# A recurrent layer's state split four and four rows between its two halves, with reordered semaphore waits and moved matmuls

## What was changed

The halves become four and four rows. On TensorE the matmul that adds the decayed first half (L1267) waits first for the outer product and then for the decayed state, where it was the other way round. In the tail, ScalarE's and TensorE's pairs of waits are put in the other order too. One matmul of the feed-forward part goes from place 10 of a turn to place 9. Matmuls whose result is not read (`stand_in`) are added: six at place 0 of turns 1 and 2, and five at place 9 of the last two turns.

```diff
--- before.py
+++ after.py
@@ -16,7 +16,7 @@
     N = 32
     IG = P // (B * NB)
     NI = N // IG
-    ROWS = (3, 5)
+    ROWS = (4, 4)
     KQ = NB * N + N + NB
     CH = P // B
     NC = T // CH
@@ -635,8 +635,10 @@
                     act.wait_ge(outer_ready[1], (c - 1) * CH)
                 nc.scalar.activation(kn_bank[c % 2], kn_ring[:, :, :], ACT.Copy).then_inc(kn_banked, 1)
 
-            def norm_apply(n, dst, src, ready, c):
+            def norm_apply(n, dst, src, ready, c, free=None, count=0):
                 act.wait_ge(shift_ready[n], c + 1)
+                if free is not None:
+                    act.wait_ge(free, count)
                 nc.scalar.activation(dst, src, ACT.Identity, bias=shift[:, n:n + 1], scale=crs[:, n:n + 1]
                                      ).then_inc(ready, 1)
 
@@ -729,8 +731,11 @@
                 nc.scalar.activation(sq_th[:, :, :].rearrange("p t i -> p (t i)"), tile_of(bank, 0), ACT.Tanh, scale=0.5)
                 nc.scalar.activation(tile_of(bank, 1), tile_of(bank, 0), ACT.Square).then_inc(sq_a_ready, 1)
 
-            def copy_x1nT(c):
+            def copy_x1nT(c, last=False):
                 act.wait_ge(x1nT_psum, c + 1)
+                if last:
+                    act.wait_ge(gate_psum, c)
+                    act.wait_ge(up_psum, c)
                 nc.scalar.activation(x1nT[:, :], psT, ACT.Copy).then_inc(x1nT_ready, 1)
 
             def gate(c):
@@ -747,8 +752,10 @@
                 nc.scalar.activation(up[:, :, :].rearrange("p m t -> p (m t)"), PS[:, UP_BANK.get(c, SQ), :], ACT.Copy
                                      ).then_inc(up_ready, 1)
 
-            def gelu(dst, psum, ready, c):
+            def gelu(dst, psum, ready, c, used=None):
                 act.wait_ge(psum, c + 1)
+                if used is not None:
+                    act.wait_ge(used, c)
                 nc.scalar.activation(dst[:, :, :].rearrange("p m t -> p (m t)"), PS[:, GATE_BANK.get(c, F), :], ACT.Gelu
                                      ).then_inc(ready, 1)
 
@@ -760,32 +767,26 @@
                     nc.scalar.dma_start(bo_own[own, :, b], bo[own]).then_inc(bo_spread, 16)
 
             def y_norm_last(c):
-                act.wait_ge(x1_ready, c)
-                norm_apply(NORM_Y, yn[:, :], tile_of(Y_BANK[c], 0), yn_ready, c)
+                norm_apply(NORM_Y, yn[:, :], tile_of(Y_BANK[c], 0), yn_ready, c, x1_ready, c)
 
             def x1_norm_last(c):
-                act.wait_ge(x1nT_psum, c)
-                norm_apply(NORM_X1, x1n[:, :], x1[:, c % X1R], x1n_ready, c)
+                norm_apply(NORM_X1, x1n[:, :], x1[:, c % X1R], x1n_ready, c, x1nT_psum, c)
 
             def copy_x1nT_last(c):
-                act.wait_ge(gate_psum, c)
-                act.wait_ge(up_psum, c)
-                copy_x1nT(c)
+                copy_x1nT(c, True)
 
             def gelu1_last(c):
-                act.wait_ge(h2_psum, c)
-                gelu(g1, h1_psum, g1_ready, c)
+                gelu(g1, h1_psum, g1_ready, c, h2_psum)
 
             def gelu2_last(c):
-                act.wait_ge(o_psum, c)
-                gelu(g2, h2_psum, g2_ready, c)
+                gelu(g2, h2_psum, g2_ready, c, o_psum)
 
             def o_norm_last(c):
-                act.wait_ge(o_staged, c)
                 if c < NC - 1:
-                    norm_apply(NORM_O, on[:, :], tile_of(DOWN_BANK[c], 0), on_ready, c)
+                    norm_apply(NORM_O, on[:, :], tile_of(DOWN_BANK[c], 0), on_ready, c, o_staged, c)
                 else:
                     act.wait_ge(shift_ready[NORM_IN], NC + 1)
+                    act.wait_ge(o_staged, c)
                     nc.scalar.activation(on[:, :], tile_of(DOWN_BANK[c], 0), ACT.Identity, bias=shift[:, NORM_IN:NORM_IN + 1],
                                          scale=crs[:, NORM_IN:NORM_IN + 1]).then_inc(on_ready, 1)
 
@@ -1262,8 +1263,9 @@
         def _(pe):
             def add_decayed(g):
 
+
+                pe.wait_ge(outer_ready[0], g + 1)
                 pe.wait_ge(bS_ready[0], g + 1)
-                pe.wait_ge(outer_ready[0], g + 1)
                 nc.tensor.matmul(PS[:, A, 0:ROWS[0] * N], ident[:, :], bS[:, HALF[0]].rearrange("p i j -> p (i j)"), start=False,
                                  stop=True, skip_group_check=True).then_inc(pre_ready[0], 1)
 
@@ -1408,21 +1410,26 @@
                                  ).then_inc(vb_psum, 1)
 
             SUM_Q_AT = {0: (0, 3), 1: (3, 8), 2: (8, 13), 3: (13, 18), 4: (18, 22), 5: (22, 26), 6: (26, 29), 7: (29, 32)}
-            H1_AT = {6: (0, 3), 7: (3, 6), 8: (6, 11), 9: (11, 14), 10: (14, 16)}
+            H1_AT = {6: (0, 3), 7: (3, 6), 8: (6, 11), 9: (11, 15), 10: (15, 16)}
             H2_AT = {11: (0, 6), 12: (6, 11), 13: (11, 16)}
             PROJECT_AT = {13: (0, 1), 14: (1, 4), 15: (4, 8)}
 
 
 
-            STAND_IN_AT = {-1: (15,), 0: range(CH), 1: range(6, 16), 2: range(6, 14), 3: (10,)}
+
+            STAND_IN_AT = {-1: (15,), 0: range(CH), 1: range(6, 16), 2: range(6, 14), 3: (10,), NC - 2: (9,), NC - 1: (9,)}
 
             def stand_in(n, k):
                 bank = F
                 if k == 3:
                     bank = SQ
                     pe.wait_ge(bo_ready, 2 * k)
+                elif k >= NC - 2:
+                    bank = Z
+                    pe.wait_ge(yn_ready, k - 1)
+                    pe.wait_ge(r_staged, NC)
                 for i in range(n):
-                    nc.tensor.matmul(tile_of(bank, i % MH), ident[:, :], ident[:, :], start=True, stop=True, skip_group_check=True)
+                    nc.tensor.matmul(tile_of(bank, 3 if k >= NC - 2 else i % MH), ident[:, :], ident[:, :], start=True, stop=True, skip_group_check=True)
 
             def pe_between(p, k):
                 if p == 4:
@@ -1432,6 +1439,9 @@
                         turn_r(k + 1)
                     if real(k + 2):
                         transpose_xn(k + 2)
+                if k in (1, 2) and p == 0:
+
+                    stand_in(6, 1)
                 if real(k - 1) and p in SUM_Q_AT:
                     sum_q(k - 1, *SUM_Q_AT[p])
                 if real(k + 2):
@@ -1494,7 +1504,7 @@
                     last.then_inc(psum, 1)
 
             def hidden1_last(c, n0, n1):
-                hidden_last(h1, u, u_ready, h1_psum, c, n0, n1)
+                hidden_last(h1, u, (u_ready[1], u_ready[0]), h1_psum, c, n0, n1)
 
             def hidden2_last(c, n0, n1):
                 hidden_last(h2, g1, (g1_ready,), h2_psum, c, n0, n1)
```

## The computation

```python
def step(S, inp):
    ...
    retrieved = jnp.einsum('bnij,bnj->bni', S, kn)
    delta = v_t - retrieved
    outer = delta[..., :, None] * kn[..., None, :]
    S_upd = jnp.tanh(beta_t[..., None] * S + outer)
    w = uw[..., None, None]
    S_new = (1.0 - w) * S + w * S_upd
    Sq = jnp.einsum('bnij,bj->bni', S_new, q_t)
    ...
x = x + _layernorm(attn(_layernorm(x)))
x = x + _layernorm(ffn(_layernorm(x)))
```

## The kernel as it stood

| what | value |
|---|---|
| time, median of 3 runs | 1265.05 us (1262.69 to 1265.13) |
| profiled execution's own time | 1264.94 us |
| its span in the trace | 1263.1 us |
| VectorE (DVE) busy | 1204.3 us, 95% of the span |
| GpSimd (POOL) busy | 1001.7 us, 79% |
| TensorE (PE) matmuls busy | 949.7 us, 75% |
| ScalarE (ACT) busy | 861.4 us, 68% |
| chain of work that ended last | DVE 85%, issue 8%, PE 4% |
| granted TensorE clock, mean | 0.995 |

### One profiled run, no edit

One profiled execution on the slowest core, in us unless ns is written; L12 is line 12 of the kernel. 1 busy time (PEld: TensorE's weight loads), 2 busy tenths in 40 slices (PEclk: granted clock), 3 DMA queues, 4 the chain that ended last, 5 costly groups with the idle time before them and its releaser, 6 DMA issues.

```text
span 1263.1 us, 28684 instructions
## 1 busy us (share of the span) xinstructions
PE 949.7 (75%) x7122; PEld 846.5 (67%) x7122; DVE 1204.3 (95%) x6183; ACT 861.4 (68%) x2792; POOL 1001.7 (79%) x2107
## 2 busy tenths in 40 slices
PE   5677777777777777777777777777777777777787
PEld 4576666666666666666666666666666666666687
DVE  5999999999999999999999999999999999999961
ACT  4676677777777777777777777777777777776642
POOL 3789888888888888888888888888888888877752
PEclk9999999999999999999999999999999999999999
DMA  2411111111111101111110111110111111011000
GB/s 66 152 34 30 33 35 35 20 21 37 33 35 37 24 22 32 35 34 37 36 22 19 37 33 36 36 28 19 30 34 35 36 37 20 19 34 32 5 10 7
DMA packets 163127, 41.55 MB, mean 33 GB/s; under 512 B 135313, under 2 KB 152977, under 8 KB 162961
## 3 DMA queue, kind: packets, MB, share of 16 engines
q1 hardware_dynamic: 162112, 39.64, 14.4%
q10 hardware_dynamic: 848, 0.07, 0.1%
HBM read 28.46 MB, written 9.11 MB: 30 GB/s over the span
## 4 chain that ended last, share of the span: by engine, by line
DVE 85%; issue 8%; PE 4%; ACT 1%; POOL 1%; DMA 0%; ACTq 0%; SPq 0%; POOLq 0%
DVE Pk L904 19%; DVE S L935 19%; DVE delta L910 16%; DVE PS L918 10%; DVE PS L926 8%; DVE cst L963 3%; DVE gate_t L980 2%; DVE shift L971 1%; DVE bo L955 1%; DVE cmv L967 1%; PE PS L1278 1%; DVE PS L948 1%; DVE xpT L990 1%; PE PS L1363 1%; PE PS L1311 1%
## 5 line engine op out<-in xcount | busy, mean ns | idle before, releaser
L466 POOL TENSOR_TENSOR bS<-S,vb_ring 128x96 f32<-128x96 f32 x1022 | 414.9, 406 | 198.3 <-DVE S L935 195.9
L630 ACT ACTIVATE PS<-PS 128x96 f32<-128x96 f32 (+1 forms) x1024 | 267.8, 262 | 302.8 <-PE PS L1267 169.3
L625 ACT ACTIVATE G<-S,r_ring 128x96 f32<-128x96 f32 (+1 forms) x1024 | 406.7, 397 | 42.1
L1267 PE MATMUL PS<-bS,ident 128*128 128x96 f32 x1024 | 222.1, 299 | 262.3 <-DVE PS L918 256.2
L1267 PEld LDWEIGHTS PS<-bS,ident 128*128 128x128 f32 x1024 | 153.1, 189 | 344.2 <-POOL bS L466 309.1
L457 POOL TENSOR_TENSOR Pq<-S,q_ring 128x256 f32<-128x256 f32 x512 | 376.4, 735 | 0.7 <-DVE S L935 0.7
L935 DVE SCALAR_TENSOR_TENSOR S<-PS,r_ring,G 128x96 f32<-128x96 f32 (+1 forms) x1024 | 350.3, 342 | 2.4 <-ACT PS L630 2.3
L1278 PE MATMUL PS<-Pq,ident 128*128 128x128 f32 x2048 | 280.3, 281 | 31.2 <-POOL Pq L457 31.2
L918 DVE TENSOR_TENSOR PS<-delta,PS 128x96 f32<-128x96 f32 (+1 forms) x1024 | 293.9, 287 | 1.3
L904 DVE TENSOR_TENSOR Pk<-S,PS 128x96 f32<-128x96 f32 (+1 forms) x1024 | 287.3, 281 | 2.8 <-POOL Pk L447 0.7
L910 DVE TENSOR_REDUCE delta<-Pk 128x3 f32<-128x99 f32 (+1 forms) x1024 | 288.1, 281 | 1.4
(11 more groups left out here) (118 smaller groups left out, 1179.3 us busy)
## 6 DMA issues: line engine op xcount, KB each, us to landing
q_ring<-q_scratch SPq DMA_DIRECT2D x32, 256.0 KB
kn_ring<-kn_scratch SPq DMA_DIRECT2D x32, 256.0 KB, 3.0
vb_scratch<-vb_st SPq DMA_DIRECT2D x32, 128.0 KB, 4.9
vb_ring<-vb_scratch SPq DMA_DIRECT2D x32, 128.0 KB, 2.1
bo_own<-bo SPq DMA_DIRECT2D x252, 8.0 KB, 1.9
x_in<-x_dram SPq DMA_DIRECT2D x32, 64.0 KB
kn_scratch<-kn_st SPq DMA_DIRECT2D x126, 16.0 KB
out_dram<-o_st SPq DMA_DIRECT2D x31, 64.0 KB
```

Source lines behind the costliest of these rows:

```text
L466: nc.gpsimd.tensor_tensor(bS[:, HALF[h]], S[:, (g - 1) % SR, HALF[h]], vb_ring[:, c % 2, 1, HALF[h], s].unsqueeze(2).to_broadcast([P, ROWS ...
L625: nc.scalar.activation(G[:, HALF[h]], S[:, (g - 1) % SR, HALF[h]], ACT.Copy, scale=r_ring[:, c % 2, 1, s:s + 1]).then_inc(G_ready[h], 1)
L630: nc.scalar.activation(U[h], pre[h], ACT.Tanh).then_inc(U_ready[h], 1)
L1267: nc.tensor.matmul(PS[:, A, 0:ROWS[0] * N], ident[:, :], bS[:, HALF[0]].rearrange("p i j -> p (i j)"), start=False, stop=True, skip_group_ ...
```

## Forecast, written ahead of the run

The prediction took the loop's 512 steps to bound the time, with VectorE almost never idle in them. VectorE's saving of 16 us gave 1249 us, plus about 5 us of waits: 1254 us, range 1245 to 1296.

## Measured

The kernel now needs 0.92% more time.

The changed kernel took 1275.70 us (median of 4 runs, 1275.22 to 1276.43), against 1263.87 us before in the same job: a ratio of 1.0092, with a 95% interval from 1.0079 to 1.0104. It is 11.8 us slower, where 1254 us, 10 to 11 us faster, was forecast.

A forecast was written before the change was run, and what follows sets the result against it.

The forecast's parts named there:

- VectorE's own saving: In VectorE's add of the decayed state, second half: 32 columns less save 31 ns a step, 16 us in all.
- The wait without the reordered semaphores: At the first half's blend: path 1.23 us, VectorE's work 1.12; a wait of 0.11 us a step, 56 us.
- What the reordered waits give back: At TensorE's matmul: 0.08 to 0.1 of the 0.11 us a step comes back; 5 to 15 us stay.
- the sign: Whole kernel's time: faster by over 0.2% at 0.55, within 0.2% at 0.08, slower by over 0.2% at 0.37.
- The small edits: The tail's reordered waits and the moved TensorE matmul: under 1 us, an estimate.
- The strongest way to slower: At the first half's blend: reordered waits give nothing, 0.11 us waited every step, 1249 + 56 = 1305 us.
- the two cases that the prediction had: Whole kernel's time: 1254 us with about 5 us of waits, or 1305 us if reordered waits give nothing.

## Looking back

### Why the prediction was wrong

The forecast was 1254 us, faster by about 10 us; measured was 1275.70 us, slower by 11.8 us. The time lies within the range given (1245 to 1296), on its slower side.

**Main cause.** In each of the 512 steps VectorE makes the first half's outer product, TensorE adds the decayed state to it by a matmul, ScalarE takes the tanh, and VectorE blends the result into the state; in between, VectorE works for the other half. With four and four rows this path through TensorE and ScalarE became longer than the VectorE work that had covered it: from the start of the outer product to that of the blend it takes 1.166 us, and VectorE's own work in that time 1.118, by the kernel in which the blend does not wait. The blend now waits for the tanh in every step, starting 0.035 us after the tanh's end where it was 0.078 us before. That wait costs 29.4 us in 511 steps, shown by taking it away: with the path's matmul shortened from 0.49 to 0.23 us (bf16 operands, one matmul record where fp32 has two: the one-pass matmul) and VectorE's program unchanged, the kernel took 1246.26 us. Against the 29.4 us stand the savings on VectorE and, nearly all at one waiting place, those of the other edits: 29.43 - 15.07 - 3.26 = 11.1 us, and 11.8 was measured. This sum closes by its making, as its terms are the differences along a chain of four kernels; the evidence is the size of each.

**VectorE's own saving: right.** The forecast was 16 us, from 32 columns less in the one add that only the second half has. The kernel with the change and the one-pass matmul, where the path is not waited for, has steps 0.0295 us shorter, 15.1 us in all, than the kernel with everything of the change but the rows. The distance from the add's start to the next VectorE start fell from 0.234 to 0.200 us. The table of the Trainium skill's page "VectorE: DVE Perf Modes", in the section on the TRN2 errata, gives 120 cycles plus one per element at 0.96 GHz for VectorE from PSUM to SBUF, its row nearest to this add, which reads and writes PSUM. An estimate from it, 33 ns for 32 columns, agrees with that fall; its fixed part does not, as by it 128 columns would be 258 ns against the 0.200 us measured.

**The wait without the reordered semaphores: right, the total a little small.** The forecast was that the blend could start 1.23 us after the outer product's start and that VectorE's work in between takes 1.12, a wait of 0.11 us a step, 56 us. With the rows alone changed the kernel took 1310.95 us. The two distances were 1.232 and, in the kernel with the change and the one-pass matmul, 1.118 us. The steps of the first were 2.421 - 2.295 = 0.126 us longer than those of the second, 64 us. The difference from 0.11 is mostly a second cost: after a blend that had to wait, the next VectorE operation started 0.268 us later instead of 0.258.

**What the reordered waits give back: this step failed.** On TensorE the matmul's two waits were put in the other order, the late one first. The prediction put it so: "if that carries over, 0.08 to 0.1 of the 0.11 comes back, and some 5 to 15 us of waits stay". It counted the earlier start of the matmul's record as an earlier result. The start did move as foretold, from 0.147 to 0.056 us after the outer product's end, but the matmul's record grew from 0.46 to 0.49 us with it: in the old order the weight load starts 0.03 us ahead of the matmul, in the new one both records start together. The tanh's end moved by 0.067 us, and a step by 0.068 us, 35 us instead of 41 to 51. Both misses point the same way: 64 - 35 = 29 us of waits stayed, not 5 to 15, and that turned the sign. The sum itself leaned the same way. It took 5 us of waits, which needs 0.1 us back; the matmul starts that it compared, 0.14 and 0.06 us, give 0.08, so 15 us of waits and some 1264 us, about the time of before.

**The small edits.** The moved matmul and the reordered waits of the tail were put at under 1 us, and the added matmuls whose result is not read at nothing. With everything of the change but the rows the kernel took 1261.77 us, 0.9971 times before (0.996 to 0.9983); 3.1 us of it came at one of the sixteen steps of a turn, where VectorE's statistics wait for a product of the step before. Of that, 1.3 us is one turn in which TensorE's clock fell in the kernel before and not in this one. Which edit did it stays open, but the other 1.8 us, the same 0.067 us in each of 27 turns, cannot come from the added matmuls, as 26 of these turns have none.

**The strongest way to slower** was named as reordered waits that give nothing, at 1305 us. They gave something, only not enough: the outcome lay between the two cases that the prediction had, and the sign hung on a term of two hundredths of a microsecond a step.

### What to carry to other kernels

When work is split between two halves that cover each other's latency, an even split is not an aim in itself: for the half whose path leaves the engine, a larger share both lengthens that path and shortens its cover. Here four and four rows lost 11.8 us with the long matmul on the path; with the short one the kernel was 15 us faster than with three and five. Measure the cover as the distance from the tanh's end to the blend's start, less the smallest handover seen (0.035 us here), and not by the blend's idle time, which was 1.6 us while the wait cost 29 us. For a changed order of waits, compare the ends of what follows (here the next engine's start), since a record that starts earlier may only last longer.

### What the runs showed of the hardware

For a matmul with two waits, the order counted: with the late semaphore waited for first, the weight load started about 0.056 us after the outer product's end, with it second about 0.11, and the result came 0.067 us sooner. The trace does not show why.

An fp32 matmul stands in the trace as two weight loads and two matmul records (0.49 us for 128 columns), a bf16 one as one of each (0.23 us).

Making TensorE's share of a step smaller slowed the old kernel. With the one-pass matmul in the old kernel its mean granted clock fell from 0.995 to 0.958 and the kernel took 1271.82 us, against 1265.37. In seven turns a product ran at 0.50 (1.2 GHz), 1.92 us instead of 1.06, and VectorE waited for it. The stretch of 3 us ahead of one of them had TensorE busy for 1.70 us; but a turn earlier it was busy for 1.72 us there and the clock held, so that share alone does not tell where it falls. The three kernels without the added matmuls, the moved one and the reordered waits had this at that place in one turn (before), one (the rows alone changed) and seven (the one-pass matmul in the old kernel); the three with them in none. The one-pass matmul in the changed kernel kept 0.988 and lost 1.4 us at another place. Which of these edits, or the shorter steps, kept the clock there was not tried.
